# Splitting a pair's down product around the next up product, and moving a bias permutation behind the dispatch's copies

### What is the reference?

```python
h = jax.nn.relu(jnp.einsum('bsd,hd->bsh', x, Wr1) + br1)
score = jnp.einsum('bsd,ed->bse', h, Wr2) + br2
_, idx = jax.lax.top_k(score, K)                      # K = 2
mask = (jax.nn.one_hot(idx, E) > 0).any(axis=-2)      # E = 8
w = jax.nn.softmax(jnp.where(mask, score, -jnp.inf), axis=-1)
out = jnp.zeros_like(x)
for e in range(E):
    mid = jax.nn.relu(jnp.einsum('bsd,fd->bsf', x, W1[e]) + b1[e])   # 768 -> 3072
    ye = jnp.einsum('bsf,df->bsd', mid, W2[e]) + b2[e]               # 3072 -> 768
    out = out + w[..., e:e + 1] * ye
```

### What does the change do?

The down product of a pair is cut by output half `c`. Half 0 comes right behind the pair's own turn, and waits for the ReLUs block by block (`h2T_ready` is raised once for each of the three blocks instead of once for all). Half 1 comes behind the next pair's up product, and releases the slots. On VectorE the six copies of the dispatch move ahead of the bias permutation and the small operations beside it.

```diff
-                def down(U):
-                    pe.wait_ge(sem("h2T_ready"), T + U + 1)
-                    for c in range(2):
-                        for f in range(3):
-                            b = (f * 12 + KD) * P + c * HD
-                            for j in range(4):
-                                last = mm(ps[32 * j:32 * j + 32, 2 + c, 0:HD], h2T[:, f, 32 * j:32 * j + 32],
-                                          unit(owner(U, j))[:, b:b + HD], start=U == 0 and f == 0,
-                                          stop=U == UPE2 - 1 and f == 2)
-                                if c and f == 2 and j >= 2:
-                                    used(owner(U, j), last)
-                        if U == UPE2 - 1 and c == 0:
-                            last.then_inc(sem("y2_first"), 1)
+                def down(U, c):
+                    for f in range(3):
+                        if c == 0:
+                            pe.wait_ge(sem("h2T_ready"), 3 * (T + U) + f + 1)
+                        b = (f * 12 + KD) * P + c * HD
+                        for j in range(4):
+                            last = mm(ps[32 * j:32 * j + 32, 2 + c, 0:HD], h2T[:, f, 32 * j:32 * j + 32],
+                                      unit(owner(U, j))[:, b:b + HD], start=U == 0 and f == 0,
+                                      stop=U == UPE2 - 1 and f == 2)
+                            if c and f == 2 and j >= 2:
+                                used(owner(U, j), last)
+                    if U == UPE2 - 1 and c == 0:
+                        last.then_inc(sem("y2_first"), 1)
...
                     else:
-                        down(U - 1)
+                        down(U - 1, 1)
                     turn(U)
-                down(UPE2 - 1)
+                    down(U, 0)
+                down(UPE2 - 1, 1)
...
-                            last.then_inc(sem("h2T_ready"), 1)
+                                last.then_inc(sem("h2T_ready"), 1)
...
                 last.then_inc(sem("onehots_ready"), 1)
-
+                for k in range(KD):
+                    v.wait_ge(sem("xsel2_done"), 2 * k + 2)
+                    copy(xsel2c[:, k, 1, :], ps[:, 1, 0:SLOTS2 // 2]).then_inc(sem("xsel2_v"), 1)
 
                 is_at = rk[:, 0, 1, :, :]
                 tt(fb1x, S("fb1").rearrange("p (e f) -> p f e", e=E2).unsqueeze(1).to_broadcast([P, E2, FT2, E2]),
...
                 link(red(rsm[:, 3, :], rt[:, 1, :, :], AX.X, ALU.add))
-                for k in range(KD):
-                    v.wait_ge(sem("xsel2_done"), 2 * k + 2)
-                    copy(xsel2c[:, k, 1, :], ps[:, 1, 0:SLOTS2 // 2]).then_inc(sem("xsel2_v"), 1)
-
                 for h in range(NH):
```

### What did one profiled run look like?

How to read it: one execution, slowest core, us unless ns; L and a number is a source line. 1 busy time by engine, 2 the same in 40 slices (tenths; PEclk the granted TensorE clock), 3 DMA queues, 4 the chain that set the end, 5 groups by cost and what they waited for, 6 DMA issues and landing times.

```text
span 2596.7 us, 33389 instructions
## 1 busy us (share of the span) xinstructions
PE 1992.4 (77%) x14586; PEld 1080.3 (42%) x14586; DVE 543.2 (21%) x930; ACT 509.6 (20%) x932; POOL 288.5 (11%) x381
## 2 busy tenths in 40 slices
PE   9999999998668566667767766666667877789877
PEld 5743477335464222223333422222256433347643
DVE  6037610773453000000000000000062200000111
ACT  1059711984120000000000000000031111111100
POOL 1127700771010000000000000000010000000000
PEclk9999999999869878788887887777786989899979
DMA  5520022001404999999999999999900999998603
GB/s 190 133 110 1 1 110 110 1 1 40 180 1 186 428 429 429 430 429 429 427 429 428 428 428 428 411 429 423 428 9 7 395 385 387 377 381 332 251 1 158
DMA packets 80343, 686.66 MB, mean 264 GB/s; under 512 B 42953, under 2 KB 42953, under 8 KB 43346
## 3 DMA queue, kind: packets, MB, share of 16 engines
q1 hardware_dynamic: 80210, 684.67, 63.9%
HBM read 683.86 MB, written 0.79 MB: 264 GB/s over the span
## 4 chain that ended last, share of the span: by engine, by line
PE 48%; DMA 33%; ACT 9%; DVE 7%; issue 2%; SPq 1%; POOL 0%; DVEq 0%; POOLq 0%; ACTq 0%
DMA ring<-in_weights 18%; DMA late<-in_weights 15%; PE ps L627 8%; ACT ps L1476 5%; PE ps L996 4%; PE ps L1007 3%; PE ps L1199 3%; PE ps L762 3%; PE ps L1175 2%; PE ps L935 2%; PE ps L1159 2%; PE ps L1216 2%; ACT late L1451 2%; PE ps L776 1%; PE ps L639 1%
## 5 line engine op out<-in xcount | busy, mean ns | idle before, releaser
L996 PE MATMUL ps<-ring,scratch 128*32 128x256 f32 x3120 | 241.5, 457 | 165.4 <-DMA ring<-in_weights 165.4
L1782 DVE TENSOR_TENSOR scratch<-ps,qTs 128x1024 f32<-128x1024 f32 x192 | 231.2, 1223 | 203.2 <-ACT ps L1476 201.2
L996 PEld LDWEIGHTS ps<-ring,scratch 128*32 128x32 f32 x3120 | 107.0, 127 | 296.1 <-DMA ring<-in_weights 209.6
L1905 DVE TENSOR_TENSOR scratch<-scratch,ps 128x128 f32<-128x128 f32 x96 | 27.6, 288 | 917.6 <-ACT scratch L1559 917.6
L1476 ACT ACTIVATE ps<-ps,bgr 128x1024 f32<-128x1024 f32 x192 | 204.9, 1084 | 30.4 <-PE ps L762 28.8
L762 PE MATMUL ps<-late 64*128 64x512 f32 x768 | 200.4, 628 | 10.0 <-DVE scratch L1782 9.0
L996 PE MATMUL ps<-late,scratch 128*32 128x256 f32 x1488 | 119.9, 472 | 77.0 <-DMA late<-in_weights 65.9
L1559 ACT ACTIVATE scratch<-ps 128x128 f32<-128x128 f32 x96 | 26.6, 277 | 761.5 <-PE ps L996 761.5
L1007 PE MATMUL ps<-ring,scratch 128*32 128x384 f32 x1040 | 139.3, 637 | 23.9 <-ACT scratch L1561 23.9
L537 POOL TENSOR_TENSOR scratch<-scratch 128x512 f32<-128x512 f32 x96 | 121.7, 1267 | 300.9 <-DVE scratch L1782 294.6
L1199 PE MATMUL ps<-ring,scratch 128*32 128x384 f32 x768 | 117.4, 563 | 40.2 <-DMA ring<-in_weights 21.8
(11 more groups left out here) (327 smaller groups left out, 2475.5 us busy)
## 6 DMA issues: line engine op xcount, KB each, us to landing
ring<-in_weights SPq DMA_DIRECT2D x198, 2304.0 KB, 21.0
late<-in_weights SPq DMA_DIRECT2D x90, 2304.0 KB, 21.4
qTs<-in_qT SPq DMA_DIRECT2D x32, 96.0 KB, 3.0
x<-in_x SPq DMA_DIRECT2D x1, 768.0 KB, 4.6
out<-x SPq DMA_DIRECT2D x1, 768.0 KB, 3.3
sm<-in_small SPq DMA_DIRECT2D x1, 347.0 KB, 5.3
bgr<-in_small SPq DMA_DIRECT2D x16, 0.8 KB
scratch<-in_edges SPq DMA_DIRECT2D x1, 51.0 KB, 2.0
```

The source lines that it names most:

```text
L996: last = mm(ps[32 * j:32 * j + 32, 0, 0:2 * P], xe[par][:, 3 * part + kk, :], unit(u)[:, b:b + 2 * P], start=part == 0 and kk == 0, stop=p ...
L1782: tt(prod(c)[:, bs, :, :], ps[:, b:b + 2, :].rearrange("p a (i n) -> p a i n", n=NB), q_re[:, c % 4, c // 4, :].rearrange("p (b i) -> p b ...
```

### How long did it take before?

| | |
|---|---|
| median of 3 runs | 2601.92 us (2595.53 to 2608.27) |
| profiled execution | 2598.27 us, span 2596.7 us |
| TensorE busy | 1992.4 us, 77% |
| VectorE, ScalarE busy | 543.2 us, 509.6 us |
| chain that ended last | TensorE 48%, DMA 33%, ScalarE 9%, VectorE 7% |
| up products of the pairs, L1199 | 2032.4 to 2311.4 us, 1152 matmul records |
| down products of the pairs, L1216 | 2041.2 to 2321.2 us, 1152 matmul records |
| weight transfers | 288 of 2304 KB, 21.0 and 21.4 us median from issue to landing |

### What was expected?

The prediction took the paired passes to be bound by a loop of slot release and weight transfer. Gains of 18 us from pairs and 1 at pass ends, less 5 at the start, made 14 us: 2588 us, range 2578 to 2598.

### What happened to the run time?

Run time went down by 0.61%.

| | before | after |
|---|---|---|
| median of 9 runs | 2599.0 us (2590.73 to 2608.27) | 2581.43 us (2573.72 to 2597.84) |
| span of the profiled execution | 2596.7 us | 2579.8 us |
| ratio of the times, 95% interval | | 0.9939 [0.9913, 0.9966] |

The changed kernel is 0.6% faster: 17.6 us by the medians, about 16 us by the ratio (9 to 23 by its interval), 16.9 us by the spans of the two profiled executions. The forecast was 2588 us, in 2578 to 2598.

The account below looks back on a forecast made before the run.

Parts of the forecast that it names:

- What bounded the kernel: Paired passes: a loop of slot release and weight transfer, about 24.9 us for two pairs, 12.45 us each.
- The gain of a pair: Paired passes: half a down product moved into the wait brings a pair to about 11.45 us, 1.0 us each over 18.
- That part of the earlier release is lost in the queue: Paired passes: some of the 1.95 us saved per two pairs queues behind the transfer still under way; no separate size.
- The end of each pass: Last down product of each pass: waits for two ReLUs instead of six, 1 to 2 us in all, summed as 1.
- The cost at the start: Dispatch gains 1.2 us, combine-weight turn slides about 5, first slot comes free 5.7 later; partly made up, 5 us charged.
- The sum: Whole kernel: 18 us from pairs plus 1 at pass ends minus 5 at the start, 14 us gained.
- the gain was passed on whole: Lone passes behind the paired ones: bound by TensorE, they pass the gain on; no size of their own.
- The strongest case for a slower kernel: Paired passes: transfers stretch by the earlier release, pace stays 12.45 us, only late start counts: about 2607 us; slower, chance 0.05.

### Why was the prediction right, and where its sizes were off?

**What bounded the kernel: right.** The prediction took the paired passes for a loop of slot release and weight transfer, and so they were. A weight slot was refilled when TensorE released it; one round of landing, up product, down product, release and transfer covered two pairs and took 24.8 us on average, at 381 GB/s, with TensorE waiting between. The main cause of the gain is that the change shortens landing to release from 9.9 us on average (0.14 + 5.85 + 3.89) to 6.2 us (0.14 + 4.08 + 1.95), so that the transfers run on without a gap: 424 GB/s, and 11.23 us for a pair where it was 12.43. (The averages are over the eight rounds of two pairs on the chain before and the ten after.) From the first refill to the end of the paired passes the changed kernel takes 251.6 us instead of 276.0, 24.4 us less. With the split alone the kernel took 2573.2 us (ratio to before 0.9904 [0.9883, 0.9925]); with the permutation moved alone it took 2606.1 us (1.0027 [1.0009, 1.0045]) and gained nothing.

**The gain of a pair: right in kind, mis-sized, 1.0 us forecast and 1.2 us measured, over 20 pairs instead of 18.** The prediction's 1.0 us is the 1.95 us of down product that leaves each round, halved. It said that some of this would be lost in the queue of transfers, but took nothing off for it, and it left out the granted clock. Measured, a round of two pairs lost 1.95 us of down product and 1.8 us of up product, and its transfer grew by 1.4 us: 2.4 us, 1.2 for a pair. That 1.0 came near to 1.2 is therefore in part luck, as the two omissions pull against each other.

The clock, in the kernel before: of the ten waits for weights on the chain, nine were 3.5 to 6.4 us long, and the up products behind them took 5.4 to 7.0 us; behind the tenth, of 2.15 us, the up product took 4.08 us. Three of the ten (start us, us, engine, instruction, idle time before it):

```profile
2135.77 0.52 PE L1199 MATMUL ps<-late,scratch 128*32 128x384 f32 x3 [2.15 <-DMA ring<-in_weights]
...
2183.59 5.38 PE L1199 MATMUL ps<-ring,scratch 128*32 128x384 f32 x48 [5.48 <-DMA ring<-in_weights]
...
2207.72 0.86 PE L1199 MATMUL ps<-late,scratch 128*32 128x384 f32 x3 [4.74 <-DMA ring<-in_weights]
```

The matmuls behind the 4.74 us took 0.86 us against 0.52, which is the 1.2 GHz level. The split puts 2 us of work into the wait and leaves waits of at most 2.8 us; between 2080 and 2290 us the clock stays at 1.00, which is 2.4 GHz, and the up product on the chain takes 4.08 us. The Trainium skill, TensorE: Matmul & The Clock Gate, section "HAM oscillation — how this bites in real kernels", describes a matmul kernel whose wait for the next DMA throttles TensorE again in each round; the clock of 0.90 before and 1.00 after, in the window 2080 to 2290 us, agrees with that.

Two runs took the parts apart. With filler matmuls in the waits and nothing released ahead of a down product, the up product took 4.08 us behind every landing on the chain, and the paired passes ended 16.4 us earlier than before (kernel 2584.7 us, 0.9951 [0.9929, 0.9973] of before). With half of the down product left out of six pairs in eight and the clock as low as ever (0.85), they ended 13.2 us earlier (kernel 2586.1 us, 0.9964 [0.9942, 0.9987]). Together these would be 29.6 us, and the changed kernel has 24.4. That fits a floor set by the transfers, as the 4.7 MB of a pair (two units of 2304 KiB) at 424 GB/s are 11.1 us and a pair already takes 11.23; no run shows that nothing else takes part.

**That part of the earlier release is lost in the queue: right, but the sum took nothing off for it.** The transfer on the chain grew from 14.25 us on average to 15.6 us. One that the changed kernel issued at 2074.00 us found the pair before it still under way: the up product that waited for that pair started at 2079.00 us, and the next one, which waited for this transfer, at 2090.06 us, 11.06 us later, about the time that 4.7 MB take at 424 to 430 GB/s. The kernel with the whole down product behind its own turn freed slots earlier still and gained no more (2577.0 us, 11.15 us a pair, 421 GB/s), but it says nothing of the queue, as TensorE, and no transfer, was its limit. The first transfer of the changed kernel met an empty queue and took 13.46 us, some 2.4 us more than the pair's bytes. The Trainium skill, DMA: Bandwidth & Descriptors, section "Anatomy of one DMA — SWDGE (gpsimd) path", gives each DMA a fixed cost of about 2.0 us beside its bytes; the transfers here are issued by SyncE, and the trace comes to a little more.

**The end of each pass: right.** The prediction counted 1 us for last down products that wait for two ReLUs instead of six. The wait is 0.61 us instead of 1.43 at each of the three pass ends, and the last of them stands on the chain. It is the only place where the finer signals show on the chain; they were not tried apart from the split.

**The cost at the start: right in kind, too small, 5 us forecast and 7.0 us measured.** The dispatch gained 1.6 us (1.2 forecast) and the turn of the combine weights slid by 4.6 us (5 forecast). The prediction let the first release slide by 5.7 us and took part of it as made up behind. It slid by 7.0 us: 4.6 us of the turn, 1.5 us because TensorE, idle for 6.27 us in front of that turn, ran the next half of a down product at the lower clock (3.63 us instead of 2.14), and 0.7 us that the split alone shows too. Nothing was made up: with the permutation moved alone the paired passes ended 7.0 us later. The six slots had been filled by then, so the transfer engines all but stood still until the first release (5 to 9 GB/s from 2046 to 2053 us).

**The sum: 24.4 - 7.0 = 17.4 us, against 18 + 1 - 5 = 14 us.** The gain is 5 us larger than forecast and the cost 2 us; that they pull in opposite directions, and the total is only 3 us off, is luck. The lone passes and all behind them took 275 us before and after, so that the gain was passed on whole, as forecast. The strongest case for a slower kernel, transfers that stretch by just what the earlier release gives, did not come: the release came 3.7 us earlier in each round of two pairs, and the transfer stretched by 1.4 us.

**What the change leaves lying** is its second part. Without the moved permutation the kernel took 8.3 us less by the medians, though the intervals of the two ratios overlap a little. By the profiles its first refill comes 6.3 us sooner and its paired passes end 3.5 us sooner. The rest was lost to the clock: in the second half of that one execution all five up products on the chain took 5.77 us, where the changed kernel has one such; why is open.

### What carries over to other kernels?

In a ring of buffers whose refill waits for the consumer, as here, the time from landing to release is part of the pace; move work out of it into the wait for the next landing, and stop counting when the transfer engines' share reaches 1.00. Work moved into a wait can pay twice, as here, when the wait was long enough to cost clock: read the durations of the matmuls behind a wait before summing, since they change with its length. Before moving an operation off one path, look at what it now stands in front of: here a dispatch that ended 1.6 us sooner came with a first refill 7.0 us later.

### What did the runs show of the hardware that was not expected?

Filler made the kernel faster. With four matmuls on unused data put into most waits it took 16 us less by the medians (2584.68 against 2600.68 us; ratio 0.9951 [0.9929, 0.9973]), with 30 us more of busy TensorE in a window of 210 us.

The length of one wait does not decide the clock. In the changed kernel the up product at 2190.42 us came behind a wait of 2.19 us and ran at full clock; with the split alone the one at 2166.35 us came behind 2.00 us and took 5.77 us; and with the whole down product behind its own turn the down product at 2066.55 us took 5.77 us instead of 4.08 behind a wait of 1.42 us. In both the granted clock fell to 0.50 while the product ran. Timelines, the changed kernel and then the one with the split alone:

```profile
2190.42 0.52 PE L1199 MATMUL ps<-ring,scratch 128*32 128x384 f32 x3 [2.19 <-DMA late<-in_weights]
```

```profile
2166.35 5.77 PE L1199 MATMUL ps<-ring,scratch 128*32 128x384 f32 x48 [2.00 <-DMA ring<-in_weights]
```

Part of the spread between executions may come from this: the split alone had 11.19 us a pair over its first ten pairs on the chain and 11.57 us over the last ten, with the same program. No run shows what makes the clock fall in one execution and hold in another.
